# A two-layer attention and expert kernel: keys and queries of the attention loaded chunk by chunk between the placings of the row maxima, rows of ones by DMA, first queries from ScalarE's queue

## The chip, the cores and the metric

The program runs on one core of one Trainium2 chip. The metric is the device time of one execution in microseconds (us). The kernel before took 4582.71 us, the median of 3 runs (4582.24 to 4583.29).

A core has five engines that run at the same time and meet at semaphores: TensorE (PE in the rows; its weight loads are PEld), VectorE (DVE), ScalarE (ACT), GpSimd (POOL) and SyncE (SP), which computes nothing here and issues DMAs. Each engine executes its own queue in order; an instruction that waits holds up everything behind it on its engine.

## The reference

The input X has 4096 rows of 256 features. The work is: a layer norm with modulation, causal attention with 16 heads of 16 features each and a rotary embedding, a residual; a second layer norm, then a block with its own RMS norm, causal attention with 16 query heads that share 4 key and value heads, a residual, and a mixture of 4 experts. Both attentions are the same computation, cut to what matters here:

```python
scores = jnp.einsum('bhqd,bhkd->bhqk', Qr, Kr) * DH ** (-0.5)
scores = jnp.where(causal[None, None], neg, scores)
pattern = jax.nn.softmax(scores, axis=-1)
heads = jnp.einsum('bhqk,bhkd->bhqd', pattern, Vh)
```

In the first (16 key heads) a softmax row has up to 4096 keys, for each of 16 heads and 4096 queries; in the second four query heads use one key head.

## The kernel before, in words

The program is a row of stages, each closed by a barrier of all engines and by SyncE clearing the stage's semaphores: setup, projection 1 (queries and keys go to DRAM as two parts each, a high and a low one), attention 1 (`att1`), output projection 1, projection 2, attention 2 (`att2`), output projection 2, router, experts. Both attentions are one function, `attention`, and only it changes.

Heads are taken in four groups of four. Queries are taken in chunks of 512, so T = 4096 gives 8 chunks (`NCH`) in a group and 32 chunks (`N`) in an attention, numbered n = 0 to 31. Chunk c of groups 0 to 2 sees keys 0 to c (in units of 512); the last group takes its chunks in the opposite order, 7 to 0. A chunk is cut into score units of 128 keys by 512 queries by 4 heads: 4(c+1) units in chunk c, 576 in an attention.

For one unit TensorE multiplies keys and queries (`scores`, L794), ScalarE takes the exponential (L695), and TensorE multiplies with the values (`values`, L809). The maximum of each row is not subtracted afterwards. It is computed ahead by a second set of products (`maxima`, L757, with queries as the rows of the result; VectorE reduces them, L708 and L713), turned by TensorE (L830), split by VectorE into two parts in `rows_sb` (L724, L726), and laid by DMA into two further rows of the query tile Q (`place_rows`, L651). The key tile K holds ones in those rows, 48 and 49 of each half of 64 partitions, so the score product with 50 rows subtracts the maximum by itself.

Tiles: K has two slots (group g uses slot g % 2), Q has six (`NQ`). In attention 1 a slot of K holds two pairs of heads (`KP` = 2), in attention 2 one (`KP` = 1), so the bytes of keys are half there.

The order of work is a list, `steps`, which `plan` writes when the program is built: first 7 steps that take only maxima (a maxima unit each), then one step for each score unit, with as many maxima units as are needed to have a chunk's maxima finished 3 units ahead of its scores. In the first chunks that is 2 or more a step, later mostly 1, at the end none. The field `rows` of a step says that the row maxima of a chunk are now complete and are placed. By this plan the rows of chunk 0 are placed in the fifth of the seven steps that stand ahead of the first score unit, those of chunk 7 at unit 109, and the maxima of chunk 9 begin at unit 113 (chunk 17: units 253 and 257 in the same way).

SyncE follows the same list. In the kernel before it first waits for GpSimd, which fills rows 32 to 63 of each half of K with 1.0 (L676), and then issues, in this order: keys and queries of chunks 0 to 5 of group 0, keys of chunks 6 and 7, and the whole of the keys of group 1 in six transfers (L634, 6 DMAs a chunk or a group; L643, 6 DMAs a chunk of queries). Only then come the placings. At the second unit of each later chunk it loads the queries of the chunk five further on, and at the second unit of a group the whole of the next group's keys.

Of the kernel before, what the change touches and what calls it, by code (L numbers as in the profile page):

```python
# [48 lines left out]
def adaln_program(nc, x, wqkv, rope, wo, g12, wmod, c_col, gate, w_all, ident, masks, lower, out):  # L49
# [469 lines left out]
    def attention(name, V, A, kv_heads):  # L519
# [82 lines left out]
        with Space(name) as s:  # L602
# [7 lines left out]
            recip = s.sb("recip", [P, 2, TPC, GROUP])  # L610
            maxi = [s.ps(f"maxi{i}", [P, 2, CHUNK]) for i in range(2)]
            sT = [s.ps(f"sT{i}", [P, CHUNK]) for i in range(3)]
            o_acc = s.ps("o_acc", [P, CHUNK])
            k_in = [s.sem(f"k_in{i}") for i in range(NCH + NGROUPS - 1)]
            q_in, rows_in = [s.sem(f"q_in{i}") for i in range(NQ)], s.sem("rows_in")
            ones_set, o_clear = s.sem("ones_set"), s.sem("o_clear")
# [5 lines left out]
            with nc.Block() as block:  # L622

                @block.sync
                def _(sp):
                    def load_k(g, start, count, arrived):
                        for half in range(2):
                            for b, part in enumerate(K_PART):
                                if MHA:
                                    src = k_dram[part].rearrange("(g p s d) t -> g s d p t", p=2, s=2, d=DH)[g, half]  # L630
                                else:
                                    src = k_dram[part].rearrange("(g p d) t -> g d p t", p=1, d=DH)[g]
                                row = half * 64 + b * DH
                                sp.dma_start(K[row:row + DH, g % 2, :, start:start + count].bitcast(F32),  # L634
                                             src[:, :, start:start + count]).then_inc(arrived, 16)

                    def load_q(n):
                        g, c = chunks[n]
                        for half in range(2):
                            for b, part in enumerate(Q_PART):  # L640
                                src = q_dram[part].rearrange("(g p s d) t -> g s d p t", p=2, s=2, d=DH)[g, half]
                                row = half * 64 + b * DH
                                sp.dma_start(Q[row:row + DH, n % NQ, :, :].bitcast(F32), src[:, :, c * CHUNK:(c + 1) * CHUNK]).then_inc(q_in[n % NQ], 16)  # L643

                    def place_rows(n, slot):
                        sp.wait_ge(taken, slot + 1)
                        for half in range(2):
                            for part in range(2):
                                row = half * 64 + ROWS + part
                                dst = Q[row:row + 1, n % NQ, :, :].rearrange("a p (j t) -> a (p j) t", j=TPC)  # L650
                                sp.dma_start(dst.bitcast(F32), rows_sb[half * 8:half * 8 + 8, part, :].bitcast(F32)).then_inc(rows_in, 16)  # L651

                    sp.wait_ge(ones_set, 2)
                    for c in range(NCH):
                        load_k(0, c * CHUNK, CHUNK, k_in[c])
                        if c < NQ:
                            load_q(c)
                    load_k(1, 0, T, k_in[NCH])
                    for s in steps:
                        if s.rows is not None:  # L660
                            place_rows(s.rows, s.rows_slot)
                        if s.unit is not None:
                            n = score_units[s.unit][0]
                            if s.unit == first_unit[n] + 1 and n >= 1:
                                g, c = chunks[n]
# [8 lines left out]
                def _(pool):  # L674
                    for half in range(2):
                        nc.gpsimd.memset(K[half * 64 + 32:half * 64 + 64, :, :, :].bitcast(F32), 1.0).then_inc(ones_set, 1)  # L676
# [702 lines left out]
```

## Time and profile before

| what | value |
|---|---|
| median of 3 runs | 4582.71 us |
| profiled execution | 4584.04 us, its span 4582.3 us |
| mean granted TensorE clock | 0.926 |
| TensorE busy | 4230.0 us, 92% of the span |
| VectorE busy | 3214.1 us, 70% |
| ScalarE busy | 2758.0 us, 60% |
| GpSimd busy | 492.3 us, 11% |

The profile is of one execution; its instructions carry the line of the kernel. A busy TensorE is not TensorE at its peak. In a row of the timeline the number in square brackets is how long the engine had sat idle before the instruction, and what released it; `SPq` is a DMA that SyncE issues, with the time for which it was issuing. A row of the windows gives for a stretch each engine's busy time with its instruction count, the granted TensorE clock (1.00 is 2.4 GHz, 0.50 is 1.2 GHz), the mean busy share of 16 DMA engines and the GB/s that they moved. The two attentions take 3250 us or so of the span: from 190 to 1840 us and from 2059 to 3660 us.

### The profile page before, as it was taken

How to read it: one execution, taken by the hardware profiler on the slowest of the kernel's cores; microseconds unless marked ns; L12 is line 12 of the kernel's file. 1: busy time of each engine (PE TensorE's matmuls, PEld its weight loads, DVE VectorE, ACT ScalarE, POOL GpSimd, SP SyncE). 2: the span in 40 equal slices, each digit the busy share in tenths (PEclk: the TensorE clock that was granted, in tenths of full speed). 3: DMA queues.
4: the chain of work that ended last, by engine and by line, in shares of the span. 5: the costliest groups of instructions: out<-in, count | busy, mean ns of one | idle time of the engine just before them, and what ended most of it. 6: DMA issues, size and time to landing. Idle time of an engine off the chain costs nothing. (4 is left out here: it accounts for less than half of the span.)

```text
span 4582.3 us, 99730 instructions
## 1 busy us (share of the span) xinstructions
PE 4230.0 (92%) x41582; PEld 2384.6 (52%) x41582; DVE 3214.1 (70%) x3526; ACT 2758.0 (60%) x5362; POOL 492.3 (11%) x354
## 2 busy tenths in 40 slices
PE   6559998999999999585999999999999989999999
PEld 4423444444444444462444444444444478888887
DVE  6458997997999992474899899899999242222233
ACT  2214886887888887221488788788888733333322
POOL 4500000000000000250000000000000013333332
PEclk8857999999999999785699999999999979999999
DMA  4330002002000000432000100100000020000001
GB/s 151 109 68 8 9 9 39 12 6 40 12 9 9 5 6 2 164 122 53 8 9 9 26 12 6 29 10 9 9 5 6 5 59 13 11 13 11 17 26 44
DMA packets 85440, 133.79 MB, mean 29 GB/s; under 512 B 13665, under 2 KB 49377, under 8 KB 84194
## 3 DMA queue, kind: packets, MB, share of 16 engines
q1 hardware_dynamic: 85058, 128.26, 10.9%
q8 instruction: 293, 4.80, 0.4%
q14 instruction: 89, 0.73, 0.1%
HBM read 87.31 MB, written 39.85 MB: 28 GB/s over the span
## 5 line engine op out<-in xcount | busy, mean ns | idle before, releaser
L695 ACT ACTIVATE att_prob<-att_sT 128x512 f32<-128x512 f32 (+3 forms) x4608 | 2327.5, 560 | 891.1 <-PE att_sT L780 546.6
L708 DVE TENSOR_REDUCE att_part_max<-att_maxi 128x2 f32<-128x1024 f32 (+3 forms) x2304 | 2580.1, 1136 | 389.9 <-PE att_maxi L771 268.5
L809 PE MATMUL att_o_acc<-att_prob,store 128*17 128x256 f32 (+1 forms) x17408 | 1363.5, 387 | 12.4 <-issue 9.7
L757 PE MATMUL att_maxi<-att_K,att_Q 48*128 48x512 f32 (+3 forms) x4608 | 1157.2, 503 | 101.6 <-DMA att_Q<-q_dram 72.1
L794 PE MATMUL att_sT<-att_Q,att_K 50*128 50x512 f32 (+3 forms) x4608 | 982.0, 400 | 73.1 <-DMA att_Q<-att_rows_sb 71.7
L757 PEld LDWEIGHTS att_maxi<-att_K,att_Q 48*128 48x128 f32 x4608 | 451.9, 193 | 1022.3 <-issue 733.7
L794 PEld LDWEIGHTS att_sT<-att_Q,att_K 50*128 50x128 f32 x4608 | 632.0, 192 | 161.7 <-DMA att_Q<-att_rows_sb 72.7
L809 PEld LDWEIGHTS att_o_acc<-att_prob,store 128*17 128x17 f32 x17408 | 317.6, 98 | 441.8 <-issue 230.2
L1201 DVE TENSOR_TENSOR moe_h<-moe_gated,moe_ps 128x512 f32<-128x512 f32 x192 | 132.2, 689 | 571.9 <-ACT moe_gated L1164 571.0
L881 POOL COPY out_As<-tok_a 128x1024 f32 x16 | 16.5, 1040 | 3246.9 <-PEq L938 3216.1
L1164 ACT ACTIVATE moe_gated<-moe_ps 128x512 f32<-128x512 f32 x192 | 114.6, 597 | 396.7 <-PE moe_ps L1232 396.7
L1153 POOL TENSOR_TENSOR moe_hl<-moe_h,moe_hh 128x512 fp32r<-128x512 f32 x192 | 249.3, 1299 | 575.6 <-ACT moe_hh L1167 575.6
L1232 PE MATMUL moe_ps<-Yh,Wh 128*128 (+1 forms) x768 | 302.2, 393 | 8.5 <-DVEq L1213 8.5
L1232 PE MATMUL moe_ps<-Yl,Wh 128*128 (+1 forms) x768 | 301.8, 393 | 0.0
L1232 PE MATMUL moe_ps<-Yh,Wl 128*128 (+1 forms) x768 | 299.3, 390 | 0.0
L1245 PE MATMUL moe_ps_y<-Wh,moe_hh 128*128 128x256 f32 x768 | 216.5, 282 | 2.8 <-POOL moe_hl L1153 2.8
L1245 PE MATMUL moe_ps_y<-Wh,moe_hl 128*128 128x256 f32 x768 | 217.4, 283 | 0.0
L1245 PE MATMUL moe_ps_y<-Wl,moe_hh 128*128 128x256 f32 x768 | 217.3, 283 | 0.0
L1167 ACT CAST moe_hh<-moe_h 128x512 fp32r<-128x512 f32 x192 | 119.2, 621 | 149.9 <-DVE moe_h L1201 149.9
L771 PE MATMUL att_maxi<-mask_q,ident_b 128*32 128x128 bf16 x4096 | 162.5, 239 | 16.7 <-issue 16.7
L1232 PEld LDWEIGHTS moe_ps<-Yh,Wh 128*128 128x128 f32 x768 | 145.4, 189 | 33.8 <-DVEq L1213 8.6
L1232 PEld LDWEIGHTS moe_ps<-Yh,Wl 128*128 128x128 f32 x768 | 144.7, 188 | 31.7
(134 smaller groups left out, 2853.4 us busy)
## 6 DMA issues: line engine op xcount, KB each, us to landing
att_Q<-q_dram SPq DMA_DIRECT2D x384, 64.0 KB, 2.4
q_dram<-qkv_parts SPq DMA_DIRECT2D x32, 512.0 KB, 3.2
att_K<-k_dram SPq DMA_DIRECT2D x18, 512.0 KB, 16.8
k_dram<-qkv_parts SPq DMA_DIRECT2D x16, 512.0 KB, 2.7
moe_raw<-w_all SPq DMA_DIRECT2D x24, 288.0 KB, 2.8
att_K<-k_dram SPq DMA_DIRECT2D x18, 256.0 KB, 9.2
qkv_xb<-x SPq DMA_DIRECT2D x8, 512.0 KB, 4.1
qkv_cos<-rope SPq DMA_DIRECT2D x8, 512.0 KB, 4.4
```

What stands on the lines that cost most here:

```text
L695: nc.scalar.activation(prob[:, u % NPROB, h, off:CHUNK], sT[q % 3][:, off:CHUNK], ACT.Exp, scale=DH ** -0.5).then_inc(exp_done, 1)
L708: nc.vector.reduce_max(part_max[n % 2][:, :, p, j, sb], tile[:, :, 0:width], AX.X).then_inc(taken, 1)
L757: mm = nc.tensor.matmul(maxi[ring % 2][:, half, 0:width], Q[rows, n % NQ, p, j * P:(j + 1) * P], K[rows, g % 2, p % KP, sb * CHUNK:sb * CH ...
L771: mm = nc.tensor.matmul(maxi[slot % 2][quarter, half, width - P:width], ident_b[:, quarter], mask_q[:, :], start=False, stop=True, skip_gr ...
L794: mm = nc.tensor.matmul(sT[q % 3][:, off:CHUNK], K[rows, g % 2, p % KP, kb * P:(kb + 1) * P], Q[rows, n % NQ, p, off:CHUNK], start=True, s ...
L809: mm = nc.tensor.matmul(o_acc[32 * h:32 * h + DH + 1, a:b], V[:, kb, g * GROUP + h if MHA else g, :], prob[:, u % NPROB, h, a:b], start=u ...
L1153: nc.gpsimd.tensor_tensor(hl[:, u % 2, :], h[:, u % 2, :], hh[:, u % 2, :].bitcast(F32), ALU.subtract).then_inc(lo_done, 1)
L1164: nc.scalar.activation(gated[:, u % 2, :], ps_1[u % 2][:, :], ACT.Silu).then_inc(silu_done, 1)
L1167: nc.scalar.copy(hh[:, u % 2, :], h[:, u % 2, :]).then_inc(hi_done, 1)
L1201: nc.vector.tensor_tensor(h[:, u % 2, :], gated[:, u % 2, :], ps_3[u % 2][:, :], ALU.mult).then_inc(multiplied, 1)
L1232: mm = nc.tensor.matmul(bank[u % 2][:, :], w, (Yh, Yl)[b][:, k, cols(c)], start=(k == 0 and (a, b) == products[0]), stop=(k == KD - 1 and ...
L1245: mm = nc.tensor.matmul(ps_y[:, j, :], (hh, hl)[a][:, u % 2, j * P:(j + 1) * P], (Wh, Wl)[b][e % 2][:, off:off + D], start=first, stop=Tru ...
```

## The change

Five things change, all in `attention`.

1. Keys come chunk by chunk in every group. `load(n)`, called right after the placing of chunk n - 2, issues the six DMAs of the keys of that chunk's place in its group and the six of its queries. Each chunk of each slot of K has a semaphore of its own. For the last group, whose first chunk needs all the keys, the keys are loaded in the course of group 2.
2. At the start SyncE issues the keys of chunk 0, the ones, the keys of chunk 1, and then waits for the placing of chunk 0. Keys and queries of chunk 2 follow that placing.
3. The queries of chunks 0 and 1 are issued by ScalarE.
4. GpSimd's fill of K goes. VectorE sets a small tile `ones` of 16 partitions to 1.0, and four DMAs lay it into the two rows of both halves and slots.
5. A placing is two DMAs of 16 pieces of 512 bytes onto two partitions each, no longer four of 8 pieces onto one.

SyncE's queue at the start of attention 1 (att_K and att_Q are the tiles K and Q, att_ones the tile of ones, att_rows_sb the row maxima; `16x2x512` is a transfer's shape). Before, from the fifth pair of keys and queries on:

```order
L634 DMA att_K<-k_dram 16x2x512 x6
L643 DMA att_Q<-q_dram 16x2x512 x6
L634 DMA att_K<-k_dram 16x2x512 x6
L643 DMA att_Q<-q_dram 16x2x512 x6
L634 DMA att_K<-k_dram 16x2x512 x12
L634 DMA att_K<-k_dram 16x2x4096 x6
L651 DMA att_Q<-att_rows_sb 1x8x128 x8
```

The first four of six such pairs stand ahead of these rows, and the placings of chunks 0 and 1 come last. Now, from the first DMA on:

```order
L633 DMA att_K<-k_dram 16x2x512 x6
L667 DMA att_K<-att_ones 2x8x1024 x4
L633 DMA att_K<-k_dram 16x2x512 x6
L651 DMA att_Q<-att_rows_sb 2x8x128 x2
L633 DMA att_K<-k_dram 16x2x512 x6
L642 DMA att_Q<-q_dram 16x2x512 x6
L651 DMA att_Q<-att_rows_sb 2x8x128 x2
```

Ahead of the first placing stood 90 DMAs, the last six of them 512 KB each; now there are 16, none above 64 KB.

ScalarE's queue at the same place, as a piece of the difference (- before, + now):

```order
-L678 UNCONDITIONAL_BRANCH
-L695 ACT_TABLE_LOAD
-L695 ACTIVATE att_prob<-att_sT 128x128 x4
-L695 ACTIVATE att_prob<-att_sT 128x256 x4
+L683 UNCONDITIONAL_BRANCH
+L642 DMA att_Q<-q_dram 16x2x512 x12
+L702 ACT_TABLE_LOAD
+L702 ACTIVATE att_prob<-att_sT 128x128 x4
+L702 ACTIVATE att_prob<-att_sT 128x256 x4
```

Twelve DMAs, the queries of two chunks, now stand ahead of the table load and the first exponential.

The diff, without lines that only change their place:

```diff
+            ones = s.sb("ones", [16, KP * T // 8], F32R)
-            k_in = [s.sem(f"k_in{i}") for i in range(NCH + NGROUPS - 1)]
+            k_in = [[s.sem(f"k_in{i}_{c}") for c in range(NCH)] for i in range(2)]
...
                     def place_rows(n, slot):
                         sp.wait_ge(taken, slot + 1)
-                        for half in range(2):
-                            for part in range(2):
-                                row = half * 64 + ROWS + part
-                                dst = Q[row:row + 1, n % NQ, :, :].rearrange("a p (j t) -> a (p j) t", j=TPC)
-                                sp.dma_start(dst.bitcast(F32), rows_sb[half * 8:half * 8 + 8, part, :].bitcast(F32)).then_inc(rows_in, 16)
-
-                    sp.wait_ge(ones_set, 2)
-                    for c in range(NCH):
-                        load_k(0, c * CHUNK, CHUNK, k_in[c])
-                        if c < NQ:
-                            load_q(c)
-                    load_k(1, 0, T, k_in[NCH])
+                        for part in range(2):
+                            row = ROWS + part
+                            dst = Q[row:row + 65:64, n % NQ, :, :].rearrange("a p (j t) -> a (p j) t", j=TPC)
+                            sp.dma_start(dst.bitcast(F32), rows_sb[:, part, :].bitcast(F32)).then_inc(rows_in, 16)
+
+                    def load(n):
+                        g, c = chunks[n]
+                        if n - NQ >= 0:
+                            sp.wait_ge(exp_done, GROUP * first_unit[n - NQ + 1])
+                        if g < NGROUPS - 1:
+                            if g >= 2:
+                                sp.wait_ge(exp_done, GROUP * first_unit[(g - 1) * NCH])
+                            load_k(sp, g, c)
+                        load_q(sp, n)
+
+                    load_k(sp, 0, 0)
+                    sp.wait_ge(ones_set, 1)
+                    for slot in range(2):
+                        for row in range(ROWS, ROWS_M):
+                            sp.dma_start(K[row:row + 65:64, slot, :, :].rearrange("a p (j t) -> a (p j) t", j=8 // KP).bitcast(F32),
+                                         ones[:, :].bitcast(F32)).then_inc(ones_in, 16)
+                    load_k(sp, 0, 1)
                     for s in steps:
                         if s.rows is not None:
                             place_rows(s.rows, s.rows_slot)
+                            if s.rows + 2 < N:
+                                load(s.rows + 2)
                         if s.unit is not None:
-                            n = score_units[s.unit][0]
-                            if s.unit == first_unit[n] + 1 and n >= 1:
-                                g, c = chunks[n]
-                                if n % NCH == 0 and g + 1 < NGROUPS:
-                                    sp.wait_ge(exp_done, GROUP * first_unit[n])
-                                    load_k(g + 1, 0, T, k_in[NCH + g])
-                                if n - 1 + NQ < N:
-                                    sp.wait_ge(exp_done, GROUP * first_unit[n])
-                                    load_q(n - 1 + NQ)
-
-                @block.gpsimd
-                def _(pool):
-                    for half in range(2):
-                        nc.gpsimd.memset(K[half * 64 + 32:half * 64 + 64, :, :, :].bitcast(F32), 1.0).then_inc(ones_set, 1)
+                            g, c = chunks[score_units[s.unit][0]]
+                            if g == NGROUPS - 2 and c and s.unit == first_unit[score_units[s.unit][0]] + 2:
+                                sp.wait_ge(exp_done, GROUP * first_unit[g * NCH])
+                                for there in range(c - 1, NCH if c == NCH - 2 else c):
+                                    if c < NCH - 1:
+                                        load_k(sp, g + 1, there)
...
                 def _(act):
+                    load_q(act, 0)
+                    load_q(act, 1)
...
                 def _(dve):
+                    nc.vector.memset(ones[:, :].bitcast(F32), 1.0).then_inc(ones_set, 1)
...
-                                pe.wait_ge(k_in[c if g == 0 else NCH + g - 1], 16 * n_kdma)
+                                for k in range(c + 1) if g == NGROUPS - 1 else (c,):
+                                    pe.wait_ge(k_in[g % 2][k], 16 * n_kdma * (g // 2 + 1))
...
-                            pe.wait_ge(rows_in, (n + 1) * 64)
-                            pe.wait_ge(ones_set, 2)
+                            pe.wait_ge(rows_in, (n + 1) * 32)
+                            pe.wait_ge(ones_in, 64)
```

## Rows read from the trace of the kernel before

**Rows 1.** First part of the page: busy us, share of the span, instructions.
```profile
PE 4230.0 (92%) x41582; PEld 2384.6 (52%) x41582; DVE 3214.1 (70%) x3526; ACT 2758.0 (60%) x5362; POOL 492.3 (11%) x354
```

**Rows 2.** Waits, whole span: who waited for whom, us, times, longest us.
```profile
PE att_maxi L757 <- DMA att_Q<-q_dram: 72.1, 2, 43.2
PE att_sT L794 <- DMA att_Q<-att_rows_sb: 71.7, 2, 43.1
```

**Rows 3.** Timeline at the start of attention 1: start, us, engine, line, what.
```profile
189.87 27.54 POOL L676 MEMSET att_K<- 32x16384 f32 x2 [6.77 <-POOLq L120]
...
220.17 2.75 SPq L643 DMA_DIRECT2D att_Q<-q_dram  x6
...
226.04 0.47 PE L757 MATMUL att_maxi<-att_K,att_Q 48*128 48x128 f32 x2 [43.16 <-DMA att_Q<-q_dram]
...
233.87 0.47 PE L757 MATMUL att_maxi<-att_K,att_Q 48*128 48x128 f32 x2 [0.36 <-DVE att_part_max L708]
...
236.08 0.28 DVE L726 TENSOR_TENSOR att_rows_sb<-att_maxi,att_rows_sb 16x128 fp32r<-16x128 f32 x1
...
253.30 8.47 SPq L634 DMA_DIRECT2D att_K<-k_dram  x18
...
288.88 0.47 PE L794 MATMUL att_sT<-att_Q,att_K 50*128 50x128 f32 x2 [43.15 <-DMA att_Q<-att_rows_sb]
...
295.22 0.48 PE L757 MATMUL att_maxi<-att_K,att_Q 48*128 48x128 f32 x2
```

**Rows 4.** Timeline at the start of attention 2.
```profile
2058.88 13.89 POOL L676 MEMSET att_K<- 32x8192 f32 x2 [7.05 <-POOLq L120]
...
2080.36 0.47 PE L757 MATMUL att_maxi<-att_K,att_Q 48*128 48x128 f32 x2 [28.97 <-DMA att_Q<-q_dram]
...
2128.57 0.47 PE L794 MATMUL att_sT<-att_Q,att_K 50*128 50x128 f32 x2 [28.51 <-DMA att_Q<-att_rows_sb]
```

**Rows 5.** Windows: chunk 9, 10 (12 units), 17; chunks 9 and 17 of attention 2.
```profile
735.00:774.10 39.10, 27.01 (x318) 12.24 (x314) 17.48 (x22) 15.41 (x34) 0.00 (x0) 0.74 0.55 70
774.10:804.20 30.10, 29.76 (x352) 13.55 (x349) 29.72 (x27) 23.88 (x50) 0.00 (x0) 1.00 0.05 14
1116.00:1147.70 31.70, 22.65 (x318) 11.29 (x310) 17.21 (x22) 15.13 (x33) 0.00 (x0) 0.84 0.67 85
...
2576.50:2606.90 30.40, 28.57 (x322) 12.53 (x314) 17.41 (x22) 15.29 (x33) 0.00 (x0) 0.66 0.21 34
...
2949.00:2974.50 25.50, 21.82 (x318) 10.76 (x314) 16.89 (x22) 15.30 (x34) 0.00 (x0) 0.93 0.25 41
```

**Rows 6.** Timeline of TensorE in the first of those stretches.
```profile
744.21 0.29 PE L771 MATMUL att_maxi<-mask_q,ident_b 128*32 128x128 bf16 x2 [7.04 <-issue]
```

**Rows 7.** DMA queues from 735 to 745 us: packets, MB, share of 16 engines.
```profile
q1 hardware_dynamic: 103, 1.16, 101.9%
...
q8 instruction: 1, 0.02, 1.2%
```

**Rows 8.** DMA queues from 230 to 250 us, in the loading of single chunks.
```profile
q1 hardware_dynamic: 1908, 2.61, 49.8%
q8 instruction: 1, 0.02, 0.4%
```

**Rows 9.** Timeline around the placing of chunk 7's rows in attention 1.
```profile
637.41 11.41 SPq L651 DMA_DIRECT2D att_Q<-att_rows_sb  x6
...
645.38 0.33 PE L757 MATMUL att_maxi<-att_K,att_Q 48*128 48x128 f32 x2
```

**Rows 10.** Windows: chunk 2, a loading of queries, the last three chunks of attentions 1 and 2.
```profile
354.50:418.20 63.70, 59.66 (x454) 23.39 (x454) 54.50 (x54) 23.98 (x50) 0.00 (x0) 0.61 0.03 8
...
650.00:655.00 5.00, 4.90 (x88) 2.56 (x80) 3.37 (x6) 3.46 (x8) 0.00 (x0) 1.00 0.32 83
...
1803.60:1836.90 33.30, 32.30 (x358) 12.27 (x350) 1.36 (x4) 21.79 (x51) 0.00 (x0) 0.74 0.01 2
3630.30:3657.50 27.20, 26.21 (x358) 11.65 (x350) 1.36 (x4) 21.39 (x51) 0.00 (x0) 1.00 0.01 2
```

More of the change, by code:

```diff
@@ L613, in attention @@
             o_acc = s.ps("o_acc", [P, CHUNK])
-            k_in = [s.sem(f"k_in{i}") for i in range(NCH + NGROUPS - 1)]
+            k_in = [[s.sem(f"k_in{i}_{c}") for c in range(NCH)] for i in range(2)]
             q_in, rows_in = [s.sem(f"q_in{i}") for i in range(NQ)], s.sem("rows_in")
-            ones_set, o_clear = s.sem("ones_set"), s.sem("o_clear")
+            ones_set, ones_in, o_clear = s.sem("ones_set"), s.sem("ones_in"), s.sem("o_clear")
             scores_ready, exp_done, pv_done = s.sem("scores_ready"), s.sem("exp_done"), s.sem("pv_done")
@@ L622, in attention, with load_k @@
             with nc.Block() as block:
+                def load_k(eng, g, c):
+                    for half in range(2):
+                        for b, part in enumerate(K_PART):
+                            if MHA:
+                                src = k_dram[part].rearrange("(g p s d) t -> g s d p t", p=2, s=2, d=DH)[g, half]
+                            else:
+                                src = k_dram[part].rearrange("(g p d) t -> g d p t", p=1, d=DH)[g]
+                            row = half * 64 + b * DH
+                            eng.dma_start(K[row:row + DH, g % 2, :, c * CHUNK:(c + 1) * CHUNK].bitcast(F32),
+                                          src[:, :, c * CHUNK:(c + 1) * CHUNK]).then_inc(k_in[g % 2][c], 16)
@@ L624, in _, with load_q @@
+                def load_q(eng, n):
+                    g, c = chunks[n]
+                    for half in range(2):
+                        for b, part in enumerate(Q_PART):
+                            src = q_dram[part].rearrange("(g p s d) t -> g s d p t", p=2, s=2, d=DH)[g, half]
+                            row = half * 64 + b * DH
+                            eng.dma_start(Q[row:row + DH, n % NQ, :, :].bitcast(F32), src[:, :, c * CHUNK:(c + 1) * CHUNK]).then_inc(q_in[n % NQ], 16)
                 @block.sync
@@ L625, in _ @@
                 def _(sp):
-                    def load_k(g, start, count, arrived):
-                        for half in range(2):
[L628 to L635, printed above, removed]
@@ L637, in load_q @@
-                    def load_q(n):
-                        g, c = chunks[n]
-                        for half in range(2):
[L640 to L643, printed above, removed]
@@ L645, in place_rows @@
                     def place_rows(n, slot):
                         sp.wait_ge(taken, slot + 1)
-                        for half in range(2):
-                            for part in range(2):
-                                row = half * 64 + ROWS + part
-                                dst = Q[row:row + 1, n % NQ, :, :].rearrange("a p (j t) -> a (p j) t", j=TPC)
-                                sp.dma_start(dst.bitcast(F32), rows_sb[half * 8:half * 8 + 8, part, :].bitcast(F32)).then_inc(rows_in, 16)
@@ new lines, in load @@
+                    def load(n):
+                        g, c = chunks[n]
+                        if n - NQ >= 0:
[7 more added lines that the diff above has]
+                    sp.wait_ge(ones_set, 1)
@@ L721, in _ @@
                             if n:
-                                dve.wait_ge(rows_in, n * 64)
+                                dve.wait_ge(rows_in, n * 32)
                             tile = maxi[ring % 2][0:GROUP * TPC, 0, 0:P]
```

2 lines of the change are left out of this document (removed).

## The prediction

> **What bounds the kernel now.** I read the busy times first. The reader is to see that TensorE is busy for 92% of the span [rows 1], so a change that moves only loads can pay only where TensorE stands still or where its clock is low. The waits say where it stands still because of a DMA: twice for queries, 72.1 us together, and twice for the placed row maxima, 71.7 us [rows 2]. Both are at the starts of the attentions. The timeline shows how they come about. In attention 1 GpSimd fills K from 189.87 for 27.54 us, and SyncE may issue nothing before; TensorE begins at 226.04. VectorE has the row maxima of chunk 0 ready at 236.08 + 0.28 = 236.4, yet SyncE is still issuing loads, and the last eighteen, begun at 253.30, end with the whole of group 1's keys. The first score product comes at 288.88, after 43.15 us of an idle TensorE [rows 3]. Attention 2 is the same with half the bytes of keys: 13.89 us of fill, then 28.51 us of idle time [rows 4].
>
> The third place hides from the waits. Chunk 9 is the second of group 1 and is worked on while the whole of group 2's keys is loaded. Its 8 units take 39.1 us with 34 instructions on ScalarE, and chunk 10, with 50 in 30.1 us and no such load, gives 30.1/50 = 0.602 us an instruction [rows 5]. TensorE's longest pause there, 7.04 us, is released by "issue", so by no semaphore [rows 6]. Meanwhile the data queue q1 takes 101.9% of 16 DMA engines, and the queue that brings instructions, q8, has one packet: 1.2% of 16 engines over 10 us is 1.9 us for it [rows 7], against 0.4% over 20 us, 1.3 us, where chunks are loaded singly and q1 has 49.8% [rows 8]. I read this as TensorE waiting for its own instructions behind the 3 MB of keys. That the loss is 29 us or so in attention 1 and half of it in attention 2, with half the keys, supports it.
>
> **The change part by part.** The sum is made against the profiled execution, 4584.04 us (span 4582.3), 1.33 above the median of 4582.71.
>
> *The fill goes.* SyncE and ScalarE issue at once after the barrier. Saved is the fill, and the time for which the first queries were issued behind the first keys: 27.54 + 2.75 = 30.3 us in attention 1, which puts TensorE's start at 195.7, and 13.89 + 2.75 = 16.6 us in attention 2 [rows 3, 4]. No row shows a DMA issued by ScalarE. If the two queues hinder each other entirely, 2.75 us are lost again in each. Landing took 3.1 us (226.04 less 222.92, the end of the issue of the first queries), and no more than these can be gained beside. I take the full saving, as 49.8% of the DMA engines leave room for both [rows 8]. The twelve issues on ScalarE take 5.5 us by SyncE's rate; behind them stand the table load and the first exponential, which is not due for 20 us.
>
> *The stall of the first score product goes.* Row maxima 30.3 us earlier are ready at 206.1. Two DMAs by 5.5 us a dozen are some 1.4 us (the old four had half the pieces each), and landing takes 3.1 us at most as for the first queries [rows 3]: there by 210.6. TensorE comes to the score product at 288.88 - 43.15 - 30.3 = 215.4, so 43.15 us go, and in attention 2 28.5 us [rows 3, 4]. What is late next: chunk 2's keys and queries are issued only after that placing, 207.5 + 5.5 + 3.1 = 216.1, and its first product, at 295.22 before, is now due at 221.8. That is 5.7 us of room.
>
> *The bulk loads go.* With 33.5 instructions at 0.602 us the 8 units should take 20.2 us. Against the four stretches of 39.1, 31.7, 30.4 and 25.5 us that is 18.9 + 11.5 + 10.2 + 5.3 = 45.9 us [rows 5]. The bounds are 0, if the pause has another cause, and 45.9. I take it all, because single chunks leave half of the DMA engines' time and TensorE paused in none of them.
>
> *A load that is now late.* Chunk 9's keys and queries are issued after the placing of chunk 7, at 637.41 in the old time, and chunk 9's first product came at 645.38 [rows 9]. Now: 637.41 + 1.35 for the placing + 5.5 for twelve issues + 1.85 (2080.36 less the end of the issue of the first queries, 2078.5, by 2058.88 + 13.89 + two issues of 2.8) to 3.1 us of landing = 646.1 to 647.4. That is 0.7 to 2.0 us late, and behind this product stand the scores and values of the same step, so TensorE idles. Chunk 17 and attention 2 have the same plan: four times 1.4 = 5.6 us added.
>
> *Ones by DMA.* Four transfers of 64 KB stand between the keys of chunks 0 and 1. Issued like placings, 2.7 us, they put the issue of chunk 1's keys at 195.3 to 198.1 and their landing at 201.2. These are due at 195.7 + (233.87 - 226.04) = 203.5 [rows 3]. No row shows such a transfer. At the best 256 KB pass at the 130 GB/s of rows 8 in 2 us and are hidden; if they run on 2 engines, 130/16 x 2 = 16 GB/s, they end 16 us after 193 at 209, and with landing chunk 1 is 8 us late. I take 1 us.
>
> *Small things.* Six more semaphores are cleared at each attention's end. A barrier with 33 clears leaves GpSimd idle for 6.77 us [rows 3], at most 0.2 us each: 2 x 0.5 = 1 us. There are 24 more loads of a chunk of keys in each attention; a loading of queries costs TensorE 0.1 us of 5 [rows 10], so between 0 and 4.8 us: 2.4. VectorE's small memset and the further waits of the last group lie beside other work; at nothing and nothing.
>
> The ramp stays as it was, I think: chunk 2 takes 63.7 us at a clock of 0.61 with VectorE busy for 54.5 of them [rows 10]. With two maxima units a step TensorE cannot run ahead of VectorE, and the clock fell there with 86% of VectorE's time taken.
>
> Removed: 30.3 + 43.15 + 16.6 + 28.5 + 45.9 = 164.5. Added: 5.6 + 1 + 1 + 2.4 = 10. Net 154.5, so 4429.5 for a profiled execution and 4428 for a median.
>
> **A rule weighed.** On issuing the first queries from ScalarE the rows show an issue of 2.75 us for six transfers and engines half idle meanwhile. The Trainium skill, page "DMA: Bandwidth & Descriptors", section "Issuing engines are not separate DMA queues", holds that a second issuing engine saves only the sequencer's issue time. By that rule the edit is worth 2.75 us an attention and not a second bandwidth, which is the term above.
>
> **The rivals.** *A, the ones hold up chunk 1.* As worked out, 8 us more in attention 1 and, with half the bytes, none in attention 2: 4435. For it: the transfer has two partitions on one side, and the loads of the rows have sixteen. Against it: no row. The Trainium skill, page "DMA: Bandwidth & Descriptors", section "Why a DMA increments its semaphore by 16 and not by 1", says that such a transfer uses the largest number of engines that divides both sides' outer counts, here 2 of 2 and 16. If the placings do the same, they are 16 pieces of 512 bytes and still short.
>
> *B, the pauses at the group changes have another cause* (the short chunks there, say). Then 45.9 us stay and the time is 4474. For it: "issue" names nobody. Against: the clock and the pause follow the load's length, not the order of work, which is the same in both attentions.
>
> *C, the clock rises early in the ramp.* With no idle gap of 43 us before it, TensorE might hold 2.4 GHz through chunks 1 to 3. VectorE's 54.5 of 63.7 us says that at most 9 us are to be had in chunk 2 and as many in 1 and 3 together: 18 in each attention, 4392. Against: in the stretch of chunk 2, 65 us after the gap, it was still at 0.61. The last three chunks of attention 1 ran at 0.74 and took 33.3 us, those of attention 2 at 1.00 took 27.2 [rows 10]: 6 us can go or come by the clock alone.
>
> *D, slower.* The score product of each attention waits for the ones. If the DMA lays them so slowly that the first waits last 155/2 = 77 us longer than now, all is lost: that is 256 KB still not down at 215 + 77 = 292, so less than 256 KB / 99 us = 2.6 GB/s. A third of one sixteenth of the rate of rows 8 is needed for it; I see no reason.
>
> *E, the change doesn't take the stall away*, since the first placing still waits for the transfers ahead of it: then up to 71.7 us stay, 4500. Only 16 transfers of 64 KB are ahead, so this asks for what A asks, ten times over.
>
> **How the numbers follow.** My forecast, with its terms within their bounds, 0.60; A 0.14; B 0.10; C 0.10; E 0.03; D 0.02; no change 0.01. Predicted is 4428. The range takes A (4435 and, with all four late loads at 2 us, both issue times lost and 4.8 for the chunk loads, 4447) and half of B (4451), and on the other side C, with all the small costs at nothing: 4390 to 4458. What this kernel's measurement can tell from no change is 0.2%, 9 us: faster 0.96, same 0.02, slower 0.02.
>
> **What would show it.** Right: TensorE's first product 6 us after the barrier in both attentions; no idle time before the first score product; no "issue" pause of several us and no fall of the clock at chunks 9 and 17, their 8 units in 20 to 22 us; a wait of 1 to 2 us before chunk 9's first product, released by a DMA of queries. Wrong: a wait for keys or queries at chunk 1 (A); pauses without a bulk load (B); the ramp's chunk 2 in 55 us (C).

## The result

The changed kernel takes 4432.14 us, the median of 4 runs (4425.77 to 4437.12), against 4583.0 us of the kernel before in the same comparison (4582.24 to 4598.44). The ratio is 0.9662, 95% interval 0.9637 to 0.9688: 151 us less. Predicted were 4428 us and a range of 4390 to 4458. The profiled execution took 4427.57 us, its span 4425.8; the one before had a span of 4582.3.

Of the changed kernel, the page's first row and the rows of the waits for queries and for VectorE:

```profile
PE 4215.2 (95%) x41582; PEld 2381.2 (54%) x41582; DVE 3215.9 (73%) x3528; ACT 2759.1 (62%) x5362; POOL 451.8 (10%) x350
...
PE att_maxi L766 <- DMA att_Q<-q_dram: 34.5, 6, 15.5
PE att_maxi L766 <- DVE att_part_max L716: 22.1, 62, 0.6
```

TensorE does the same work in less time, 95% of the span and not 92% [rows 1]. The wait for queries has fallen from 72.1 us in two pieces to 34.5 us in six: the two starts, and four short ones that are new. The wait for placed row maxima [rows 2] is gone from the list.

The timeline at the start of attention 1 answers to [rows 3]; the last two rows, of attention 2, to [rows 4].

```profile
190.46 2.69 SPq L633 DMA_DIRECT2D att_K<-k_dram  x6
190.46 6.67 ACTq L642 DMA_DIRECT2D att_Q<-q_dram  x12
193.19 3.02 SPq L667 DMA_DIRECT2D att_K<-att_ones  x4
196.25 2.82 SPq L633 DMA_DIRECT2D att_K<-k_dram  x6
199.00 0.47 PE L766 MATMUL att_maxi<-att_K,att_Q 48*128 48x128 f32 x2 [15.54 <-DMA att_Q<-q_dram]
...
207.92 0.47 PE L766 MATMUL att_maxi<-att_K,att_Q 48*128 48x128 f32 x2 [1.45 <-DMA att_K<-k_dram]
...
219.12 0.31 PE L803 MATMUL att_sT<-att_Q,att_K 50*128 50x128 f32 x2
...
1959.52 2.68 SPq L633 DMA_DIRECT2D att_K<-k_dram  x6
1966.14 0.47 PE L766 MATMUL att_maxi<-att_K,att_Q 48*128 48x128 f32 x2 [14.16 <-DMA att_Q<-q_dram]
```

The loads begin at once (190.46). The first product comes 8.5 us later. The first score product, at 219.12, has no idle time before it, where there were 43.15 us. Chunk 1's keys are 1.45 us late.

The windows below are of attention 1, in order: chunks 9 and 17 (against [rows 5]), chunk 2 (against [rows 10]), chunk 7, and the last three chunks (against [rows 10]). Columns: stretch, its length, busy us of PE, PEld, DVE, ACT and POOL with instruction counts, granted clock, DMA share, GB/s.

```profile
672.10:692.50 20.40, 20.28 (x318) 10.16 (x314) 16.91 (x22) 15.19 (x34) 0.00 (x0) 1.00 0.15 42
1035.80:1056.20 20.40, 20.28 (x318) 10.21 (x314) 16.92 (x22) 15.22 (x34) 0.00 (x0) 1.00 0.28 80
...
286.40:352.50 66.10, 65.94 (x456) 26.17 (x456) 55.14 (x54) 24.05 (x49) 0.00 (x0) 0.50 0.05 14
577.30:661.50 84.20, 82.57 (x1050) 37.45 (x1050) 70.79 (x77) 67.48 (x130) 0.00 (x0) 0.98 0.14 35
1685.50:1739.40 53.90, 52.53 (x650) 22.36 (x638) 2.05 (x6) 44.34 (x99) 0.00 (x0) 1.00 0.01 2
```

Chunk 9 takes 20.4 us and no longer 39.1, at a full clock. Chunk 2, in the ramp (the first four chunks, in which the clock rises), is no faster: 66.1 us at half the clock, 63.7 before. The stretches of [rows 10] that I called the last three chunks are in truth the last two, 33.3 and 27.2 us; the three took 60.1 and 54.0 us.

The two profiled executions, term by term. A chunk's time runs from the last exponential of the chunk before to its own, that of chunk 0 from the end of its first exponential.

| term | predicted us | measured us |
|---|---|---|
| barrier to first product (36.2 to 8.5; 21.5 to 6.6) | -46.9 | -42.5 |
| first product to first score product (62.8 to 20.1; 48.2 to 19.5) | -71.65 and +1 | -71.4 |
| chunks 9 and 17 of both attentions (126.7 to 81.5) | -45.9 | -45.2 |
| late loads: chunks 7 and 15 of both (324.1 to 330.9) | +5.6 | +6.8 |
| last three chunks of attention 1 (60.1 to 54.0) | 0 | -6.1 |
| ramp, chunks 0 to 3 of attention 1 (173.7 to 177.2) | 0 | +3.5 |
| the rest | +3.4 | -1.6 |
| sum | -154.5 | -156.5 |

### The profile page after: what moved, and what is told of

The parts are those of the page before. It is cut to its first block and busy times, and to the rows that moved or that the text cites. A ratio compares the mean times of both kernels' runs of the same rounds, so it can differ in the third digit from the quotient of the medians.

```text
span 4425.8 us, 99922 instructions
## 1 busy us (share of the span) xinstructions
PE 4215.2 (95%) x41582; PEld 2381.2 (54%) x41582; DVE 3215.9 (73%) x3528; ACT 2759.1 (62%) x5362; POOL 451.8 (10%) x350
## 5 line engine op out<-in xcount | busy, mean ns | idle before, releaser
L766 PE MATMUL att_maxi<-att_K,att_Q 48*128 48x512 f32 (+3 forms) x4608 | 1156.0, 503 | 61.4 <-DMA att_Q<-q_dram 34.5
L803 PEld LDWEIGHTS att_sT<-att_Q,att_K 50*128 50x128 f32 x4608 | 631.8, 191 | 86.6 <-ACT att_prob L702 45.2
```

What stands on the lines that cost most here:

```text
L766: mm = nc.tensor.matmul(maxi[ring % 2][:, half, 0:width], Q[rows, n % NQ, p, j * P:(j + 1) * P], K[rows, g % 2, p % KP, sb * CHUNK:sb * CH ...
L803: mm = nc.tensor.matmul(sT[q % 3][:, off:CHUNK], K[rows, g % 2, p % KP, kb * P:(kb + 1) * P], Q[rows, n % NQ, p, off:CHUNK], start=True, s ...
```

## Experiments

Ratios are against the kernel before in the same comparison. All stretches are from the profiled execution of the kernel named.

### What made the pauses at the group changes

**Moved.** The kernel before, with the whole keys of the next group loaded in the sixth chunk of a group and not in the first:

```diff
-                                if n % NCH == 0 and g + 1 < NGROUPS:
+                                if n % NCH == 5 and g in (1, 2):
```

> The kernel before, with the whole keys of groups 2 and 3 loaded at the second unit of the sixth chunk of groups 1 and 2 (n = 13 and 21) and not of the first. If TensorE's pauses at chunks 9 and 17 come from its instructions waiting behind the bulk load, the pauses move with the load: chunk 9 of attention 1 falls from 39.1 to 20.2-21 us, chunk 13 rises from 60.1 by 15 to 20 us, and the time stays near 4583 (4570 to 4590). If the short chunks at the turn of a group cause them, moving the load changes nothing, 4583 with chunk 9 at 39 us. If the load hurts only where maxima and placings of the next group are due, both chunks are short and the time is 4583 - 46 = 4537.

**Cut small.** The kernel before, the same bytes at the same place in 48 DMAs of 64 KB:

```diff
-                                    load_k(g + 1, 0, T, k_in[NCH + g])
+                                    for piece in range(NCH):
+                                        load_k(g + 1, piece * CHUNK, CHUNK, k_in[NCH + g])
```

> The kernel before, with each whole load of the keys of groups 2 and 3 issued at the same place as 48 DMAs of 64 KB (32 KB in attention 2) in one run, no longer 6 of 512 KB. The same bytes. If the size of the pieces is what holds back the fetching of instructions (16 KB pieces took 2.4 us each, the 2 KB ones some 0.1), the pauses go: chunk 9 at 20 to 22 us, time 4583 - 40 to 46 = 4537 to 4543. If it is the volume of the load, 3 MB at the same 130 GB/s, little changes: 4575 to 4583.

**Cut in halves.** The same with 12 DMAs of 256 KB:

```diff
-                                    load_k(g + 1, 0, T, k_in[NCH + g])
+                                    for piece in range(2):
+                                        load_k(g + 1, piece * (T // 2), T // 2, k_in[NCH + g])
```

> The kernel before, with each whole load of the keys of groups 2 and 3 in 12 DMAs of half the length (8 KB pieces, 256 KB a DMA in attention 1), at the same place. With 48 DMAs the pauses of chunks 9 and 17 were gone, but that made the pieces small and also stretched the issue of 3 MB to some 22 us. Twelve DMAs are issued in 5.5 us, far faster than the 25 us in which they can be moved. If a backlog of data transfers in the DMA engines holds up the instruction packets, most of the loss stays: chunk 9 at 30 to 40 us. If the length of a piece does, it is halved or gone: chunk 9 at 20 to 30 us.

**Put back.** The changed kernel, with groups 2 and 3 loaded whole at the second unit of groups 1 and 2:

```diff
-                        if g < NGROUPS - 1:
-                            if g >= 2:
-                                sp.wait_ge(exp_done, GROUP * first_unit[(g - 1) * NCH])
+                        if g < 2:
                             load_k(sp, g, c)
...
-                            if g == NGROUPS - 2 and c and s.unit == first_unit[score_units[s.unit][0]] + 2:
+                            if g in (1, 2) and c == 0 and s.unit == first_unit[score_units[s.unit][0]] + 1:
                                 sp.wait_ge(exp_done, GROUP * first_unit[g * NCH])
-                                for there in range(c - 1, NCH if c == NCH - 2 else c):
-                                    if c < NCH - 1:
-                                        load_k(sp, g + 1, there)
+                                load_whole_k(sp, g + 1)
```

> The changed kernel with the keys of groups 2 and 3 loaded whole again, at the second unit of groups 1 and 2 as before the change; all the rest as changed. My sum gives 45.9 us for these loads less the part of the late loads that goes (chunk 17, about 1.5 us in each attention): 4432 + 43 = 4475, with chunk 9 of attention 1 at 39 us again. If the gain at the group changes came from something else in the change (placings of two DMAs, other order of the queries), the time stays at 4432 and chunk 9 at 20 us.

Measured: moved 4556.0 us, ratio 0.9915 (0.9881 to 0.9948); small pieces 4546.8, 0.9892 (0.9832 to 0.9952); halves 4576.8, 0.9978 (0.9957 to 0.9999); put back 4465.5, 0.9715 (0.9655 to 0.9775). The first three are within 2% of the kernel before, so the argument rests on the windows, here of attention 1. Of the moved load, chunk 9 and chunk 13:

```profile
736.40:756.80 20.40, 20.28 (x319) 10.18 (x315) 16.92 (x22) 15.21 (x34) 0.00 (x0) 1.00 0.08 23
877.30:944.40 67.10, 63.52 (x706) 27.25 (x710) 56.43 (x54) 49.99 (x98) 0.00 (x0) 0.92 0.45 54
```

Of the small pieces, chunk 9:

```profile
737.10:757.40 20.30, 20.17 (x320) 10.11 (x308) 16.84 (x22) 15.17 (x33) 0.00 (x0) 1.00 0.44 117
```

Of the halves, chunk 9:

```profile
735.70:771.40 35.70, 28.41 (x318) 13.31 (x310) 17.43 (x22) 15.36 (x34) 0.00 (x0) 0.67 0.58 76
```

Of the load put back, chunks 9 and 17:

```profile
668.30:708.30 40.00, 29.95 (x318) 12.87 (x314) 17.49 (x22) 15.39 (x34) 0.00 (x0) 0.66 0.53 68
1050.40:1086.00 35.60, 27.37 (x320) 12.56 (x311) 17.38 (x22) 15.29 (x33) 0.00 (x0) 0.66 0.56 65
```

The short chunks are not the cause: with the load elsewhere, or in small pieces, the same 8 units take 20.4 us. 117 GB/s through the whole of chunk 9 do no harm when 64 KB are issued at a time. Twelve DMAs of half the length still cost 15.3 us there and 17.1 in chunk 17 (37.5 us), against 18.7 and 11.4 before, so a piece of 16 KB is not needed for the loss. Six or twelve large DMAs are handed over in 2.7 to 5.5 us and need some 27 to be moved, while SyncE takes 25.7 us to issue the 48 small ones. So I put the loss down to the backlog. Its length is one sign: in attention 2 the pieces have 16 KB as well, but the load is moved in 13.6 us, and the loss is only 10.0 and 5.1 us. The small pieces, though, changed two things at once, the size of a piece (2 KB) and the rate of the issue; a run with small pieces and a backlog, or large pieces issued slowly, was not made.

That the backlog acts through the instructions shows in the times of the instruction packets (queue q8). The attentions of the four kernels with a bulk load (before, moved, halves, put back) have 14 pauses of TensorE of more than 1.5 us that are released by "issue", and each of them ended 2.8 to 4.0 us after an instruction packet had started. The other ten profiles have no such pause. The pause of 7.04 us [rows 6] ended 3.8 us after a packet that had followed the one before by 22.9 us.

The moved load also shows that a backlog alone is not enough. In chunk 13 it costs 6.9 us (60.1 to 67.0), not the 15 to 20 that I expected, in attention 1's chunk 21 0.5 and in attention 2 nothing. In chunk 13 a packet came 20.9 us after the one before, about as late as in chunk 9 of before, yet the pause was shorter:

```profile
896.55 0.80 PE L757 MATMUL att_maxi<-att_K,att_Q 48*128 48x512 f32 x2 [3.24 <-issue]
```

At the group's turn TensorE has 318 products in 20.4 us, in chunk 13 706 in some 60, a quarter fewer a microsecond. In the trace of before the instruction packets of q8 start at 717.48 and next at 740.41, then at 754.51; with small pieces at 719.55, 730.77, 739.11 and 745.89. So, as I read it, a packet that follows after 20 us is missed where instructions are used up fast, and in a long chunk most of the delay is covered; no run varied the number of instructions alone. In attention 2, with half the keys, the loss is not stable: 10.0 and 5.1 us before, nothing and 5.7 with the load put back, nothing with the halves. Putting it back cost 33 us between the medians and 36 between the profiled executions, not the 43 that I expected: chunks 9 and 17 gave back 40.6 us of the 45.2, and the late loads took 5.0 us less.

### The start

**The fill back.** The changed kernel, with GpSimd's fill and no ones:

```diff
+                    sp.wait_ge(ones_set, 2)
                     load_k(sp, 0, 0)
-                    sp.wait_ge(ones_set, 1)
-                    for slot in range(2):
...
+                        nc.gpsimd.memset(K[half * 64 + 32:half * 64 + 64, :, :, :].bitcast(F32), 1.0).then_inc(ones_set, 1)
```

> The changed kernel with GpSimd's fill of K in place of the small tile and the four DMAs of ones; SyncE waits for the fill, ScalarE's queries do not. If the fill is worth its whole duration, the first product of attention 1 comes 27.5 us later after the barrier and that of attention 2 13.9 us, less the 1.5 us by which the ones held up chunk 1, less what an unhindered load of the first keys wins back (3 us each): 4432 + 34 to 40 = 4466 to 4472. If the ones were the dearer of the two beyond the start, less than 20 us.

**First queries from SyncE.** The changed kernel with

```diff
                     load_k(sp, 0, 0)
+                    load_q(sp, 0)
...
                     load_k(sp, 0, 1)
+                    load_q(sp, 1)
...
-                    load_q(act, 0)
-                    load_q(act, 1)
```

> The changed kernel with the first two chunks' queries issued by SyncE: keys 0, queries 0, ones, keys 1, queries 1. In the changed kernel's trace the six loads of the first keys and the first queries, issued side by side in 2.8 us, took until 198.6 and 199.0 to land, and TensorE began 8.5 us after the barrier, as it had begun 8.6 us after the fill before. If the DMA engines are what was short, the first product comes again 8.5 us after the barrier and the time is the same within 2 us (queries 1 now come 2.8 us later, which could cost 1 to 3 us at chunk 1). If ScalarE's queue saves its 2.75 us of issue, the time is 5.5 us longer.

**Ones later.** The changed kernel with `load_k(sp, 0, 1)` moved ahead of the ones.

> The changed kernel with the keys of chunk 1 issued ahead of the four DMAs of ones. In the changed kernel the ones ended at 206.1, 12 us after their issue, with two of 16 engines busy from 202 on, and chunk 1's last keys landed at 207.8, 1.45 us late. With the ones behind, that wait is gone in attention 1 (attention 2 had none): 1.5 us faster, and nothing waits for the ones, which are due at the first score product at 218. If something else held up those keys, the wait stays.

**Unaltered**, as their measure:

> The changed kernel unaltered, as the measure for the three beside it. Its four timed runs lay at 4426, 4428, 4437 and 4437 us, so I expect again two levels some 10 us apart, median 4426 to 4437.

Measured: fill back 4472.5 us, 0.9741 (0.9681 to 0.9801), which is 40 us over the change's 4432 in another comparison; queries from SyncE 4437.5, 0.9696 (0.967 to 0.9722); ones later 4425.9, 0.966 (0.9633 to 0.9687); unaltered 4441.0, 0.9684 (0.9659 to 0.9708), 4 us above the 4426 to 4437 that I expected. The intervals of the last three overlap. Timeline of the kernel with the fill:

```profile
190.07 27.54 POOL L682 MEMSET att_K<- 32x16384 f32 x2 [6.76 <-POOLq L120]
...
217.64 5.48 SPq L633 DMA_DIRECT2D att_K<-k_dram  x12
222.35 0.48 PE L766 MATMUL att_maxi<-att_K,att_Q 48*128 48x128 f32 x2 [39.27 <-DMA att_K<-k_dram]
```

Timeline of the kernel with the queries from SyncE:

```profile
190.56 2.68 SPq L633 DMA_DIRECT2D att_K<-k_dram  x6
...
193.29 2.76 SPq L642 DMA_DIRECT2D att_Q<-q_dram  x6
...
199.11 0.47 PE L766 MATMUL att_maxi<-att_K,att_Q 48*128 48x128 f32 x2 [15.54 <-DMA att_Q<-q_dram]
```

The first product comes 32.3 us after the barrier with the fill and 8.5 us without: the fill is worth 23.7 us here, not its 27.5, because TensorE starts 4.7 us after keys are issued that are loaded alone, with their queries in place. In attention 2 it is 18.2 against 6.6 us. Of the 44 us between the two profiled executions the starts explain 35; 16 are the clock in the last three chunks of attention 1 (70.0 us against 54.0), which the rest partly offsets.

With the queries from SyncE the first product comes as early as with those from ScalarE, 8.5 us after the barrier. In attention 2 it comes 7.4 us after it, and in the seven profiles with ScalarE's queue and the keys and queries of two chunks at once 6.6 to 7.4, so at most 0.8 us are saved there; chunk 1's queries are 1.3 us late in attention 1. The DMA queues of the changed kernel bear on why. From 192 to 200 us (q1 is SyncE's, q10 ScalarE's; then the issues with their us to landing):

```profile
q10 hardware_dynamic: 534, 0.73, 62.6%
q1 hardware_dynamic: 339, 0.51, 40.7%
...
att_K<-k_dram SPq DMA_DIRECT2D x9, 64.0 KB, 5.1
att_Q<-q_dram ACTq DMA_DIRECT2D x9, 64.0 KB, 5.8
```

And from 202 to 204 us, while the ones run:

```profile
q1 hardware_dynamic: 24, 0.07, 11.3%
```

With both queues at work the engines' busy share is 103% at 1.25 MB in 8 us, 156 GB/s, hardly more than the 130 of one queue [rows 8], and a load lands in 5.1 to 5.8 us and no longer in 2.3. By these rows a packet takes 0.15 us and no longer 0.08, so the busy share doubles where the bytes do not. The ones occupy 11.3% of 16 engines, 1.8 of them. The Trainium skill, page "DMA: Bandwidth & Descriptors", section "Why a DMA increments its semaphore by 16 and not by 1", gives for such a shape the largest number of engines that divides the outer counts of both sides, here 2; the trace agrees. The price of the ones is small: with the ones later, the wait of 1.45 us is gone, and the first score product follows the first product by 19.5 us and not 20.1.

### The late loads, the placings, and a better version

**Loads one chunk earlier, ones later** (`best`):

```diff
-                            if s.rows + 2 < N:
-                                load(s.rows + 2)
+                            for n in ((2, 3) if s.rows == 0 else (s.rows + 3,)):
+                                if n < N:
+                                    load(n)
```

> The changed kernel with two edits: ones behind the keys of chunk 1, and every load one chunk earlier (the placing of chunk n is followed by the load of chunk n + 3, that of chunk 0 by chunks 2 and 3). The waits of 1.53, 1.17, 0.64 and 1.49 us ahead of the first products of chunks 9 and 17 should go, and chunks 7 and 15, which took 84.1, 82.5, 81.7 and 82.5 us, go back to 80.9: 6 us, with the ones 7.5 us less than the changed kernel. If the loss in chunks 7 and 15 is the clock's and not the wait's, only 3 us or so.

**Placings as four DMAs again**, in the changed kernel (`place_rows` as before the change):

> The changed kernel with each placing of row maxima as four DMAs onto one partition again, no longer two onto two. I priced the edit at nothing: no wait for placed rows, the same time as the changed kernel (4422 to 4447 in its runs so far). The 1.6 us more of issue on SyncE stand ahead of the load of chunks 9 and 17, whose products already wait 0.6 to 1.5 us: these waits should grow by up to 1.6 us each, some 6 us in all. If the two-partition form had been slower to land than the old one, the first score product would show it, which it does not.

**The first keys and queries alone**, on top of the better version:

```diff
                     load_k(sp, 0, 0)
+                    sp.wait_ge(q_in[0], 16 * n_qdma)
                     load_k(sp, 0, 1)
...
                     load_q(act, 0)
+                    act.wait_ge(k_in[0][0], 16 * n_kdma)
                     load_q(act, 1)
```

> The version with the ones behind the keys of chunk 1 and every load one chunk earlier, and in addition the first keys and queries alone on the DMA engines: ScalarE issues the queries of chunk 1 only when the keys of chunk 0 have landed, SyncE the keys of chunk 1 only when the queries of chunk 0 have. If the engines' rate held the first product up, it comes 5.5 to 6.5 us after VectorE's first memset in attention 1, no longer 7.3 to 7.5, and chunk 1's data still in time (due 7.8 us later): 1 to 2 us in attention 1, under 1 in attention 2. If landing itself takes so long, the start is unchanged and chunk 1 is late by 1 to 2 us.

**The better version again**, beside it:

> The same version without the staging, beside it on the same chip: 4414 to 4432 as in its first five runs, with the last three chunks of each attention at 54.0 us or, where the granted clock falls there, 6 to 22 us more. Whatever the level, its chunks 7, 9, 15 and 17 stay at 81, 20.4, 81 and 20.4 us.

Measured: better version 4426.0 us, 0.9649 (0.9624 to 0.9675), again 4430.65, 0.9672 (0.9648 to 0.9696); four DMAs 4447.9, 0.9706 (0.968 to 0.9732); staged 4445.65, 0.9694 (0.9669 to 0.9718). Chunk 7 in the window of the better version:

```profile
576.40:657.40 81.00, 80.88 (x1048) 36.58 (x1050) 70.69 (x77) 67.32 (x129) 0.00 (x0) 1.00 0.10 26
```

In the changed kernel, chunk 9's first product and the window after it:

```profile
580.92 0.33 PE L766 MATMUL att_maxi<-att_K,att_Q 48*128 48x128 f32 x2 [1.53 <-DMA att_Q<-q_dram]
...
580.00:585.00 5.00, 4.08 (x58) 2.16 (x58) 1.72 (x6) 1.29 (x4) 0.00 (x0) 0.66 0.03 7
```

With four DMAs a placing, the same product, a window soon after it, and chunk 7 as a whole:

```profile
575.74 0.33 PE L767 MATMUL att_maxi<-att_K,att_Q 48*128 48x128 f32 x2 [2.89 <-DMA att_Q<-q_dram]
...
580.00:585.00 5.00, 5.00 (x80) 2.79 (x78) 2.38 (x5) 2.17 (x6) 0.00 (x0) 0.63 0.36 89
...
570.80:657.20 86.40, 83.51 (x1048) 38.02 (x1050) 70.82 (x77) 67.43 (x129) 0.00 (x0) 0.96 0.14 36
```

Chunks 7 and 15 of both attentions take 324.1 us together without the waits, 330.9 in the changed kernel with 4.8 us of them, and 347.3 with four DMAs a placing and 12.8 us of them (2.89, 3.40, 3.39 and 3.11). A wait costs more than itself where the clock falls behind it, to 0.66 or 0.63 in these windows. It fell after the 1.53 us wait of the changed kernel, where 3.1 us were lost, and after all four waits of the kernel with four DMAs, where 4.3 to 7.0 were lost; after waits of 1.17, 0.64 and 1.49 us it stayed at 1.00. So placing by two DMAs, which I had put at no more than its 1.6 us of issue, is worth 16 us in these chunks while the loads are late. The medians say less surely: by the ratios four DMAs are 10 us slower than the unaltered kernel in its second measurement and 20 slower than in its first, and both pairs of intervals overlap.

Staging moved the first product from 7.5 to 6.9 us after VectorE's clearing of `o_acc` in attention 1 and from 6.5 to 5.7 in attention 2: 0.6 us of the 1 to 2 that I hoped for in the first, and nothing that the time shows (its median is 15 us above the better version's beside it, with overlapping intervals, its profiled execution 3.5 us). But it answers what held up the start. Its DMA queues from 191 to 197 us, when the twelve loads of chunk 0 are alone:

```profile
q10 hardware_dynamic: 288, 0.39, 46.8%
q1 hardware_dynamic: 284, 0.39, 41.1%
...
att_K<-k_dram SPq DMA_DIRECT2D x4, 64.0 KB, 5.2
att_Q<-q_dram ACTq DMA_DIRECT2D x4, 64.0 KB, 5.5
```

These twelve alone bring the busy share to 88% at 130 GB/s and land in 5.2 and 5.5 us. So the loads of chunk 1 and the ones beside them are not what ate the saved issue time: as far as these runs show, 768 KB onto 16 partitions go at about the rate of one queue, from whichever queues they come. What sets that rate is open.

The better version has the shorter trace but for one thing, the granted clock in the last chunks. These are the last three chunks of attention 1 in the second profile of the changed kernel:

```profile
1686.50:1762.60 76.10, 75.60 (x650) 26.29 (x642) 2.04 (x6) 45.81 (x100) 0.00 (x0) 0.57 0.01 1
```

It is the same 650 products as above, 76.1 us at 0.57 against 53.9 at 1.00. Over the profiles these chunks took 54 to 76 us in either attention: 60.1 and 54.0 before, 54.0 twice in the changed kernel, 76.0 and 54.0 in its second profile, 54.0 and 65.0 in the better version, 63.7 and 58.9 in its second profile. Of the difference of 15 us between better version and changed kernel in one comparison the waits explain 7; the rest lies within this scatter, and the intervals overlap. So the better version beats the kernel before clearly, and the changed kernel only by its trace.

## Why the prediction was right, point by point

- **The stall of the first score product.** Right in mechanism and size: 43.15 and 28.51 us of idle time gone, and nothing late took their place. The room of 5.7 us that I had worked out for chunk 2 held. Rivals D and E, a score product that still waits, are excluded by the same row. It is the order of the transfers that did it: with the fill back the first score product still follows the first product by 19.5 us, and with placings of four DMAs by 20.5, where it was 62.8.
- **The fill and the issue time.** The fill went. The 2.75 us for issuing on two engines did not come: from the first issue to the first product it is 8.5 us as before (8.6) in attention 1, and 6.6 against 7.6 in attention 2. The sign that I had named, a first product 6 us after the barrier in both, was missed. The step that failed is "49.8% of the DMA engines leave room for both". Two queues come to 103% at 156 GB/s where one has 49.8% at 130; busy share does not add up so. The bound that I had set against it, 2.75 us lost again in each, was nearly the case: 4.4 of 5.5 us. I had cited the Trainium skill for the price, the same page's section "Issuing engines are not separate DMA queues": only the issue time can be saved. Here even that was not, but for 1 us at most in attention 2.
- **The bulk loads.** Right in size, 45.2 for 45.9. The mechanism, instructions late behind the backlog, is borne out by the small pieces, the halves, the load put back and the packets that every pause follows. It lacked a condition, which the moved load showed: in a long chunk the same backlog costs 6.9 us or less. That dense instructions are this condition is my reading. Rival B is excluded, as the short chunks without a bulk load take 20.4 us.
- **The late load.** It came in all four places, 0.64 to 1.53 us for the 0.7 to 2.0 expected. The term was 6.8 us and not 5.6: the waits themselves made 4.8, and the clock's fall after the first of them, which I had not counted, 1.6 more.
- **The ones.** 1.45 us of wait and 0.6 us net for the 1 us taken. The sign of rival A did show, a wait for keys at chunk 1, and its two engines too, but not its 8 us: the ones finished at 206.2, not at 209, and chunk 1's last keys landed at 207.8.
- **The ramp** stayed: rival C did not come. Chunks 0 to 3 of attention 1 took 3.5 us more at a lower clock; over the profiles with and without the change they scatter by 6 us.
- **Not in the sum:** the clock in attention 1's last chunks gave 6.1 us in the profiled execution and hid most of what the missed issue time (4.4) and the slower ramp (3.5) took. The rest, put at 3.4 us of cost, came out at 1.6 of gain, of which 2.1 us lie outside the stretches from the first issue of an attention to its last exponential. So the sum's closeness to 2 us is partly luck. I had named these 6 us as coming and going; the repeated profiles show up to 22. One bound was mixed: the 4447 of the range is in the terms of the profiled execution, and for a median the same terms give 4445.

Not tried: whether the placing of rows lands later on two partitions than on one; no wait in any trace depends on it.

## What to carry to other kernels

Place a bulk load behind the small transfers that something waits for, and hand it over in pieces that are issued about as fast as they are moved: a backlog delays not only other data but the instructions of the busiest engine, and shows as a pause released by nothing. Count how many steps lie between the point that releases a load and its first use, with the issue time of all that stands between, since waits of 3 us or so on a saturated TensorE cost 4 to 7 with the clock's fall. Don't add up the busy shares of DMA queues to find room for a second one.

## What I had not expected of the hardware

- Loads onto 16 partitions from two queues moved 156 GB/s, and 130 where only twelve were under way, where one queue moved 130 at a busy share of 49.8%; landing went from 2.3 to 5.1 and 5.8 us.
- An instruction packet, which followed the one before by 7 to 12 us with the load in small pieces, came after 23 us while 3 MB were queued, and TensorE's pause ended 3.8 us after its start.
- The granted clock of the same 650 products in the last three chunks of attention 1 was 1.00, 0.86 or 0.57 from one profile to another, 54.0, 60.1 or 76.1 us, in kernels whose work there is the same. Why is open.
